# Attention set up chunk by chunk, with folded weights, level bounds from the weights and block statistics

**Profile.** One profiled execution on the slowest core, in us unless ns is written; L12 is line 12 of the kernel. 1 busy time (PEld: TensorE's weight loads), 2 busy tenths in 40 slices (PEclk: granted clock), 3 DMA queues, 4 the chain that ended last, 5 costly groups with the idle time before them and its releaser, 6 DMA issues. The chain is left out here.

```text
span 3775.7 us, 42333 instructions
## 1 busy us (share of the span) xinstructions
PE 2601.1 (69%) x11778; PEld 1334.7 (35%) x11781; DVE 2373.7 (63%) x3811; ACT 1858.3 (49%) x2478; POOL 815.0 (22%) x896
## 2 busy tenths in 40 slices
PE   5777667553333333333579899999948999999895
PEld 2333356533333333333433233333335333333231
DVE  6888574421111111111279999999764999999996
ACT  2666533210000000000059898899923898988894
POOL 0000000047777777777300000000000000000000
PEclk9998788765555555555579999999967999999997
DMA  1333300071111111111100404030210030221200
GB/s 42 105 105 113 99 11 1 15 291 26 26 26 26 26 27 26 26 27 26 25 14 9 115 9 115 9 92 28 61 52 14 9 97 23 66 58 35 60 1 18
DMA packets 159811, 184.62 MB, mean 49 GB/s; under 512 B 31698, under 2 KB 112658, under 8 KB 159636
## 3 DMA queue, kind: packets, MB, share of 16 engines
q1 hardware_dynamic: 133020, 155.24, 14.0%
q0 software_dynamic: 26624, 27.32, 3.8%
HBM read 125.84 MB, written 56.64 MB: 48 GB/s over the span
## 5 line engine op out<-in xcount | busy, mean ns | idle before, releaser
L1460 PE MATMUL psum<-counts 128*65 128x270 f32 (+1 forms) x3200 | 1226.8, 506 | 82.6 <-DVE counts L1651 63.3
L1065 POOL DMA_INDIRECT counts<-relation_table,item_lists x832 | 785.1, 944 | 457.5 <-issue 252.3
L1210 PE MATMUL psum<-counts 128*128 128x64 f32 x1664 | 408.5, 427 | 635.4 <-DMA counts<-relation_table,item_lists 633.6
L1651 DVE SCALAR_TENSOR_TENSOR counts<-counts 128x782 f32<-128x782 f32 x800 | 776.4, 971 | 95.6 <-ACT counts L1539 95.1
L1621 DVE SCALAR_TENSOR_TENSOR counts<-counts,a_level 128x782 f32<-128x782 f32 x768 | 792.3, 1032 | 16.1 <-DMA counts<-counts_table 6.7
L1539 ACT ACTIVATE counts<-psum,a_src 128x782 f32<-128x782 f32 x800 | 721.0, 901 | 136.4 <-PE psum L1449 135.0
L1532 ACT ACTIVATE psum<-counts,a_src 128x782 f32<-128x782 f32 x800 | 732.4, 916 | 24.4
L1096 DVE TENSOR_TENSOR counts<-psum,item_lists 128x512 f32<-128x512 f32 x208 | 143.6, 692 | 886.7 <-PE psum L1210 886.3
L1460 PEld LDWEIGHTS psum<-counts 128*65 128x65 f32 x3200 | 376.1, 137 | 751.5 <-issue 558.9
L1210 PEld LDWEIGHTS psum<-counts 128*128 128x128 f32 x1664 | 370.5, 328 | 674.2 <-issue 674.2
L732 ACT ACTIVATE stat<-stat,eps 128x25 f32<-128x25 f32 (+1 forms) x6 | 1.9, 317 | 1158.1 <-DVE stat L722 1158.1
(11 more groups left out here) (283 smaller groups left out, 1603.2 us busy)
## 6 DMA issues: line engine op xcount, KB each, us to landing
counts<-counts_table SPq DMA_DIRECT2D x200, 391.0 KB, 3.8
counts_table<-count_staging SPq DMA_DIRECT2D x25, 1600.0 KB, 7.1
counts<-relation_table,item_lists POOLq DMA_INDIRECT x832, 2.4
relation_table<-r_made SPq DMA_DIRECT2D x25, 512.0 KB, 5.3
counts<-a_dst_rows SPq DMA_DIRECT2D x32, 391.0 KB, 3.6
stored_lists<-counts SPq DMA_DIRECT2D x1, 832.0 KB
item_lists<-stored_lists SPq DMA_DIRECT2D x1, 832.0 KB
x_nodes<-in_x SPq DMA_DIRECT2D x1, 800.0 KB, 4.5
```

The costliest lines, as they stand in the source:

```text
L1065: nc.gpsimd.indirect_dma_start(out=rows[:, slot, u, :], out_offset=None, in_=table, in_offset=bass.IndirectOffsetOnAxis(ap=index[:, i:i + ...
L1210: nc.tensor.matmul(core.psum[:, bass.ds(blocks[u] * D, D)], hots[:, slot, u, :], rows[:, slot, u, :], start=False, stop=True, skip_group_c ...
L1460: last = nc.tensor.matmul(sums_psum[:, lo:hi], att.values[:, j, u % HEADS, :], att.expd[:, n % WEIGHT_RING, lo:hi], start=(j == 0), stop=( ...
L1651: nc.vector.scalar_tensor_tensor(expd, expd, HUGE, att.slices[:, g % SLICE_RING, :], ALU.min, ALU.mult).then_inc(weighted, 1)
```

**Old kernel.**

| what | value |
|---|---|
| device time, median of 3 runs | 3779.87 us (3772.43 to 3780.83) |
| the profiled execution: time, span | 3778.12 us, 3775.7 us |
| granted TensorE clock, mean over the span | 0.801 |
| busy: PE, DVE, ACT, POOL | 69%, 63%, 49%, 22% of the span |
| end of the relation layer's norm; first weight of attention layer 1 | 1847.3 us; 1939.2 us |
| end of layer 1's last unit; first weight of layer 2 | 2757.8 us; 2913.2 us |

**Computes.**

```python
def gat_conv(x, src, dst, n, W, att_src, att_dst, bias, concat):
    xp = (x @ W).reshape(n, H, C)
    a_s = (xp * att_src).sum(-1)
    a_d = (xp * att_dst).sum(-1)
    e = jax.nn.leaky_relu(a_s[src] + a_d[dst], 0.2)
    m = jax.ops.segment_max(e, dst, num_segments=n)
    ex = jnp.exp(e - m[dst])
    denom = jax.ops.segment_sum(ex, dst, num_segments=n)
    alpha = ex / (denom[dst] + 1e-16)
    msg = xp[src] * alpha[:, :, None]
    out = jax.ops.segment_sum(msg, dst, num_segments=n)
    ...
x = node_features @ proj_W + proj_b + type_emb[node_types]
h = gat_conv(x, src, dst, n, W0, att_src0, att_dst0, bias0, True)
h = jax.nn.relu(layer_norm(h, ln0_g, ln0_b))
h2 = gat_conv(h, src, dst, n, W1, att_src1, att_dst1, bias1, False)
h2 = jax.nn.relu(layer_norm(h2, ln1_g, ln1_b))
```

**Modification.**

- The weights of both attention layers are prepared while the relation layer gathers. The input projection, the biases and the attention vectors are folded into them, so that one matmul gives a block's 256 values and 12 columns (0.8 a_src, 0.2 a_src, level), without the separate products for a_src.
- The levels need a bound on a_src. It was the true minimum and maximum over the nodes, and is now a bound from norms of the weights, known before the nodes are.
- The set-up of a layer goes chunk by chunk: destination rows, projection, and then the raising steps of the blocks that the chunk completes.
- The norm between the two layers takes `bn_stats` of each block of 128 nodes (the first three chunks' during layer 1's last unit), and ACT applies it block by block. The bias of layer 1 is in its values.
- `core.x` becomes the first 64 of 68 columns of a tile. The relation layer turns it by 25 matmuls with the identity where there were 13 transposes of pairs.

```diff
+                meanwhile.on_sync(sp)
...
+                meanwhile.on_vector(dve)
...
-                    height = rows_of(pair)
-                    blocks = core.x[:, 2 * pair:2 * pair + height // D, :].rearrange("p b f -> p (b f)")
-                    last = nc.tensor.transpose(core.psum[0:height, pair * P:(pair + 1) * P], blocks, core.ident[:, :])
+                    for n in range(rows_of(pair) // D):
+                        last = nc.tensor.matmul(core.psum[n * D:(n + 1) * D, pair * P:(pair + 1) * P],
+                                                core.x[:, 2 * pair + n, :], core.ident[:, :], start=True, stop=True)
...
+WHOLE_BLOCKS = [BLOCKS if c == CHUNKS_OF_DST - 1 else (c + 1) * CHUNK // P for c in range(CHUNKS_OF_DST)]
+BEGUN_BLOCKS = [-(-(c + 1) * CHUNK // P) for c in range(CHUNKS_OF_DST)]
...
+class AttentionWeights:
...
+    def on_vector(self, dve):
+        core, nc, psum = self.core, self.core.nc, self.core.psum
+        chain = core.steps_of(dve)
+        dve.wait_ge(self.loaded, 16 * 14)
+        for layer, n, w, fold in ((0, 0, self.raw[0:D, 0:HD], self.raw[0:D, HD:]),
+                                  (1, 0, self.by_layer[1][:, 0, 0:HD], self.folded1[:, 0, :]),
+                                  (1, 1, self.by_layer[1][:, 1, 0:HD], self.folded1[:, 1, :])):
+            rows = w.shape[0]
+            for which in range(2):
+                chain(nc.vector.tensor_tensor(self.product[0:rows, :], w, self.vectors[0:rows, layer, which, :], ALU.mult))
+                chain(nc.vector.tensor_reduce(fold[:, which * HEADS:(which + 1) * HEADS],
+                                              self.product[0:rows, :].rearrange("p (h c) -> p h c", h=HEADS),
+                                              AX.X, ALU.add))
+            if layer == 0:
+                dve.sem_inc(self.folds_ready, 1)
...
+        first, gained, second = (self.roots[:, n * HEADS:(n + 1) * HEADS] for n in range(3))
+        least, size, by = (self.spread[:, :, n, :] for n in range(3))
+        chain(nc.vector.tensor_scalar(least[:, 0, :], first, slack * (D + 2) ** 0.5, None, ALU.mult))
+        chain(nc.vector.tensor_scalar(second, second, self.roots[:, 3 * HEADS:], slack, ALU.mult, ALU.mult))
+        chain(nc.vector.scalar_tensor_tensor(least[:, 1, :], gained, slack * HD ** 0.5, second, ALU.mult, ALU.add))
+        chain(nc.vector.tensor_scalar(size, least, 2.0, 1e-30, ALU.mult, ALU.max))
+        chain(nc.vector.reciprocal(by, size))
+        for layer, n, fold in ((0, 0, self.folded), (1, 0, self.folded1[:, 0, :]), (1, 1, self.folded1[:, 1, :])):
+            rows = GIVEN if layer == 0 else P
+            to, src = self.by_layer[layer][0:rows, n, :], fold[0:rows, 0:HEADS]
+            chain(nc.vector.tensor_scalar(to[:, HD:HD + HEADS], src, 0.8, None, ALU.mult))
+            chain(nc.vector.tensor_scalar(to[:, HD + HEADS:HD + 2 * HEADS], src, 0.2, None, ALU.mult))
+            chain(nc.vector.tensor_tensor(to[:, HD + 2 * HEADS:SOURCE], src, by[0:rows, layer, :], ALU.mult))
+            chain(nc.vector.tensor_copy(to[:, SOURCE:DESTINATION], fold[0:rows, HEADS:2 * HEADS]))
...
+            def turn_given(c):
+                if c:
+                    pe.wait_ge(turned_kept, c)
+                for i, b in enumerate(begun(c)):
+                    last = nc.tensor.transpose(psum[0:GIVEN, i * P:(i + 1) * P], core.x_ext[:, b, :], core.ident[:, :])
+                last.then_inc(turned_ready, 1)
+
+            def turn_side(c, side):
+                pe.wait_ge(normal, c + 1)
+                if c:
+                    pe.wait_ge(turned_kept, 2 * (c - 1) + side + 1)
+                if c and side:
+                    pe.wait_ge(rows_kept, 2 * c)
+                    pe.wait_ge(dst_cols_kept, c)
                 for k in range(PARTS):
-                    at, size = (c * PARTS + k) * HEADS + P, min(P, CHUNK - k * P)
-                    last = halves_of(psum[0:size, at:at + HEADS],
-                                     turned_at(c * CHUNK + k * P, c * CHUNK + k * P + size),
-                                     weights_at(HD + HEADS, HD + 2 * HEADS))
-            last.then_inc(cols_ready, 1)
-            for lo, hi in CHUNKS:
-                halves_of(psum[0:HEADS, BANK + lo:BANK + hi], weights_at(HD + HEADS, HD + 2 * HEADS),
-                          turned_at(lo, hi)).then_inc(rows_ready, 1)
-            pe.wait_ge(ends_ready, 1)
-            nc.tensor.transpose(psum[0:2 * HEADS, 2 * P:3 * P], att.ends[:, :], core.ident[:, :])\
-              .then_inc(ends_turned, 1)
-            pe.wait_ge(rows_kept, 2)
-            pe.wait_ge(diag_ready, 1)
-            nc.tensor.matmul(psum[:, 3 * P:3 * P + 2 * HEADS], core.ones[0:2 * HEADS, :],
-                             att.end_diag[0:2 * HEADS, :], start=True, stop=True).then_inc(ends_spread, 1)
-            for j in range(BLOCKS):
-                if j >= 3:
-                    pe.wait_ge(values_ready, j - 2)
-                halves_of(core.bank(1 + j % 3)[:, 0:HD], turned_at(j * P, (j + 1) * P), weights_at(0, HD))\
-                    .then_inc(projected, 1)
+                    last = nc.tensor.transpose(psum[:, side * 2 * BANK + k * P:side * 2 * BANK + (k + 1) * P],
+                                               att.hidden[:, c * PARTS + k, side * P:(side + 1) * P], core.ident[:, :])
+                last.then_inc(turned_ready, 1)
+
+            def dst_rows_of(c):
+                pe.wait_ge(turned_kept, halves * (c + 1))
+                if c:
+                    pe.wait_ge(rows_kept, 2 * c)
+                    pe.wait_ge(dst_cols_kept, c)
+                for bank, (lo, hi) in zip((2, 3), HALVES_OF_CHUNK):
+                    for n in range(halves):
+                        last = nc.tensor.matmul(core.bank(bank)[0:HEADS, 0:hi - lo],
+                                                weights[0:rows_used, n, SOURCE:DESTINATION],
+                                                turned[0:rows_used, n, c * CHUNK + lo:c * CHUNK + hi],
+                                                start=(n == 0), stop=(n == halves - 1))
+                    last.then_inc(rows_ready, 1)
+
+            def dst_cols_of(c):
+                pe.wait_ge(rows_kept, 2 * (c + 1))
+                for k in range(PARTS):
+                    size = min(P, CHUNK - k * P)
+                    last = nc.tensor.transpose(dst_cols_psum(k, size), dst_staged[c][:, k * P:k * P + size],
+                                               core.ident[0:HEADS, 0:HEADS])
+                last.then_inc(dst_cols_ready, 1)
+
+            def project(c):
+                if layer and c == CHUNKS_BEFORE:
+                    pe.wait_ge(cleared, 1)
+                for j in whole(c):
+                    if j >= 4:
+                        pe.wait_ge(values_ready, j - 3)
+                        pe.wait_ge(cols_kept, j // 2 - 1)
+                    for n in range(halves):
+                        last = nc.tensor.matmul(projected_psum(j), turned[0:rows_used, n, j * P:(j + 1) * P],
+                                                weights[0:rows_used, n, 0:SOURCE],
+                                                start=(n == 0), stop=(n == halves - 1))
+                    last.then_inc(projected, 1)
+
+            if layer == 0:
+                turn_given(0)
+                for c in range(CHUNKS_OF_DST):
+                    dst_rows_of(c)
+                    if c < CHUNKS_BEFORE:
+                        turn_given(c + 1)
+                    project(c)
+                    dst_cols_of(c)
+            else:
+                turn_side(0, 0)
+                turn_side(0, 1)
+                for c in range(CHUNKS_OF_DST):
+                    dst_rows_of(c)
+                    if c < CHUNKS_BEFORE:
+                        turn_side(c + 1, 0)
+                    project(c)
+                    dst_cols_of(c)
+                    if c < CHUNKS_BEFORE:
+                        turn_side(c + 1, 1)
             pe.wait_ge(values_ready, BLOCKS)
-            pe.wait_ge(spread_kept, 1)
+            pe.wait_ge(cols_kept, -(-BLOCKS // 2))
+            pe.wait_ge(dst_cols_kept, CHUNKS_OF_DST)
...
+            def roots(first, last):
+                lo, hi = first * PARTS, last * PARTS
+                nc.scalar.activation(att.norms[:, 3, lo:hi], att.norms[:, 2, lo:hi], ACT.Sqrt, bias=core.eps[:, 0:1],
+                                     scale=1.0 / HD).then_inc(rooted, 1)
+
+            def normalize(c):
+                act.wait_ge(scaled, 2 if c == CHUNKS_BEFORE else 1)
+                for b in range(c * PARTS, (c + 1) * PARTS):
+                    last = nc.scalar.activation(att.hidden[:, b, :], att.hidden[:, b, :], ACT.Identity,
+                                                bias=att.norms[:, 1, b:b + 1], scale=att.norms[:, 3, b:b + 1])
+                last.then_inc(normal, 1)
...
+            def node_stats(b):
+                return nc.vector.bn_stats(att.stats[:, b, :], att.hidden[:, b, :])
+
```

(159 more changed lines are left out.)

308 lines of the change are left out of this document (131 added, 177 removed).

**Outcome.** New time over old: 0.9933, so faster.

The changed kernel took 3753.88 us (median of 4 runs, 3750.92 to 3755.78) against 3779.14 us before on the same chip: a ratio of 0.9933, 95% interval 0.9921 to 0.9946, or 25 us less. The profiled execution spans 3751.8 us, where 3775.7 us were spanned before.

A forecast was written before the change was run, and what follows sets the result against it. The prediction took two set-ups, where engines work one after another, as what the change acts on. Gains of 25 and 3 us less costs of 6 and 3 gave 19 us less, 3761 us, between 3728 and 3785.

The forecast's parts named there:

- Between the layers: Set-up of layer 2, 155.4 us before: some 72 us removed, most of it coming back, 25 us gained.
- Most of it comes back as lost overlap: Layer 2 set-up: a chunk's destination rows wait for DVE's copy after raising, 8 us of DVE, then PE, three times.
- The norm's term, "about 35 us go": Between the layers: block statistics and ACT's first chunk, 12 us, replace whole-tile bias and norm steps; about 35 us go.
- The size between the layers, 130 us forecast: Length of layer 2's set-up: about 140 us at the low clock, 100 us at twice it, 130 taken.
- The first layer, 3 us forecast: Layer 1 set-up: products (19.4 us) and separate input projection go; about 89 us where 92 passed, 3 us gained.
- The relation layer, 9 us forecast: Ahead of the gather: 25 full-precision matmuls replacing 13 transposes add 6 us; the strided load may add 3.
- strided load of x: Relation layer: loading x with a stride may cost 3 us.
- the preparation of the weights hides under the gather: Relation layer: preparing the attention weights runs hidden under the gather; no time was added for it.

**Why the prediction was right, and what in it was not.**

The forecast was 19 us less than before, 3761 us; measured were 25 us less, 3753.9 us. The main cause is work taken off PE's path in the two set-ups, most of all the separate 4-column products for a_src: put back alone into the changed kernel they cost 27 us. The block-wise norm, put back to whole tiles, costs 12 us. Against this stands lost overlap, worth 43 us: PE waits in each chunk for a copy that DVE makes behind the raising. The forecast named the removed work and this wait; the agreement in size is partly luck. Its terms:

- **Between the layers, 25 us forecast, 23.7 measured.** Nearly all of the outcome lies here: the set-up of the second attention layer fell from 155.4 to 131.7 us. It is a difference of two large amounts. PE's first turning came 38.3 us earlier (9.0 us after the layer's end, not 47.3) and the small matmuls, 41.4 us, went; from the first turning on the set-up nonetheless grew from 108.2 to 122.7 us.
- **What the gain is made of.** With the separate 4-column products for a_src put back into the changed kernel it took 3775.6 us, 27 us more, which is the whole gain (ratio to before 1.0005). They lie on PE's path in both set-ups (10.5 and 15.1 us). The products for a_dst, 112 of the 212 small matmul instructions between the layers, were not put back alone. An estimate from rows: 112 times 0.195 us are 21.8 us, and the 28 small transposes in their place take four times 0.56, or 2.2 us. These terms together exceed the gain, since the lost overlap and the later gather take a part back.
- **Most of it comes back as lost overlap: right, and shown.** The forecast had read that each chunk's rows wait for a copy that DVE makes after raising the chunk. With that copy made before the raising the kernel took 3705.8 us, 43 us less than the changed one by the ratios (0.9819 to 0.9933); in the first attention layer PE's wait per chunk fell from 7.33 to 0.63 us, and the time from one chunk to the next from 17.6 to 10.9 us. In the second layer the wait comes a step earlier than forecast, ahead of the turning of the nodes (7.59 us) and not ahead of the rows. So the change won 25 us and left more than that in one misplaced copy. With that copy ahead and all raising at the end it took 3742.4 us: the chunk by chunk raising, as it was built, brought nothing and cost some 6 us by the ratios, whose intervals overlap (6.8 us by the two set-ups).
- **The norm's term, "about 35 us go", was right as a start and too high as a worth.** The first turning did come 38 us earlier. But 7.6 us of that was the bias, which went elsewhere, and each later chunk waits 3.9 us for ACT's normalizing, behind which PE turned the nodes at the lower clock (1.75 us, against 0.98 us where that pause was gone). Undone alone, the block form was worth 10.7 us of set-up. The forecast's total did not rest on the 35 us alone, but its sum for a chunk had no wait for ACT either.
- **The size between the layers, 130 us forecast and 131.7 measured, is partly luck.** The forecast took 8 us of DVE and 20 us of PE for a chunk at the lower clock, which gave 140 us, and 100 us at twice that clock; 130 was chosen between them. The period was 28.1 us, as at the lower clock, but made up differently: PE's own work was 15.6 us, at a granted clock of 0.68 over the period, with 5.0 us of waits for ACT and 7.6 us for DVE. PE's work had been put 4.4 us too high and the waits for ACT had been left out, and the two cancelled. What made the set-up 8 us shorter than that 140 can't be told, since the forecast does not list its sum.
- **The first layer, 3 us forecast, 5.5 measured.** The set-up was forecast by the same reading, at 89 us, and took 86.4; the small difference was not taken apart further.
- **The relation layer, 9 us forecast, 6.5 measured, for the wrong reason.** The forecast put 6 us on 25 full-precision matmuls in place of 13 transposes, and 3 us, for which it had no row, on a strided load of x. The 6 us are about the price of all 25 matmuls; the 13 transposes of 0.2 us that go were not taken off. The matmuls took 5.72 us where the transposes took 3.01, but the multiplications behind them began at 752.75 instead of 752.13, since before they had waited for weights in any case; and the stage began 0.3 us earlier than before, so the strided load cost nothing. The gather started 4.1 us later (795.90, not 791.75) because 14 loads of attention weights stood ahead of the edge lists and table writes: with them issued after the writes it started at 791.10 us instead of 795.90, though that kernel's time, 3750.4 us, did not fall measurably, since the gather was then held up for want of the prepared weights. The rest, 2.4 us, is a longer gather in this one execution: from the first row to the end of the norm it had 1057.9 us, the kernel before 1055.5, and four other kernels with the same relation layer 1055.5, 1055.5, 1056.5 and 1056.7.

That the preparation of the weights hides under the gather held: it ran from 792.4 to 808.3 us on DVE, and POOL did not wait. It hides with little room: with PE's first product of the gather 7.7 us later (the loads issued late) POOL stood still for 4.9 us.

**What to carry to other kernels.**

When a set-up is cut into chunks so that two engines may work side by side, look in the trace at the wait ahead of the next chunk's first instruction: a small copy placed behind the long work on its engine makes the whole thing serial, and moving it won more here (43 us) than the change itself (25 us). The matmuls of 4 columns cost what their weight loads cost, so such columns belong in a matmul that loads those weights anyway. And splitting whole-tile steps ahead of a stage by blocks is worth only what the stage doesn't wait for later: here the first turning came 30.9 us earlier for it, and 10.7 us were left. Judge such a step by undoing it alone.

**What the runs showed of the hardware.**

- In the kernel before, 212 matmul instructions with 4 moving columns took 41.41 us, with 41.35 us of weight loads beside them: 0.195 us each, at a granted clock of 0.52. Their price is that of loading 128 x 128 full-precision weights, not that of the columns. The Trainium skill, TensorE: Matmul & The Clock Gate, section "Wait — 56ns, not 53.3ns?", gives about 25 ns between starts as the least for small matmuls; the matmuls here, each with its own weights, took about eight times that.
- The clock moved inside a chunk. In the changed kernel's second set-up the 7 transposes behind a wait of 7.59 us took 1.73 us at a granted clock of 0.50 (1.2 GHz), and in the kernel without that wait 0.95 to 0.96 us at 1.00 (2.4 GHz). Over layer 1's set-up the granted clock was 0.50 in the changed kernel and in the one with the copies first; over layer 2's, from the first turning on, it was 0.67 and 0.73. So a denser schedule also ran at a better clock in layer 2, and in layer 1 it did not.
- Back-to-back work alone did not bring the higher clock. In the kernel before, PE was busy without a gap from 1898.6 to 1920 us with the projection of layer 1 (64 rows of the array) at a granted clock of 0.50; the same step in layer 2 (128 rows, 2872.7 to 2894.6 us), as gapless, ran at 1.00. What makes the difference was not tested.
